# Softmax probabilities turned by crossbar DMA transposes instead of TensorE, and the stack transfers issued from ScalarE

**Trace summary.** How to read it: one execution, slowest core, us unless ns; L and a number is a source line. 1 busy time by engine, 2 the same in 40 slices (tenths; PEclk the granted TensorE clock), 3 DMA queues, 4 the chain that set the end, 5 groups by cost and what they waited for, 6 DMA issues and landing times. The chain is left out here.

```text
span 1533.4 us, 24319 instructions
## 1 busy us (share of the span) xinstructions
PE 1507.2 (98%) x8336; PEld 1104.0 (72%) x8336; DVE 670.0 (44%) x1435; ACT 663.8 (43%) x1367; POOL 350.6 (23%) x250
## 2 busy tenths in 40 slices
PE   7999999999999999999999999999999999999998
PEld 5788888888887788888788885544468854444786
DVE  5777777767774638722133564311210042121012
ACT  5677777777885333223235432311123322111332
POOL 4455455454662333444100000000000000000000
PEclk9999999999999999999999999999999999999999
DMA  8456465464763423233233331222222214222122
GB/s 265 132 144 167 107 159 147 127 176 107 179 187 132 157 83 96 83 124 95 76 97 89 90 90 56 83 68 82 70 67 76 89 55 142 77 80 85 50 74 96
DMA packets 67511, 167.12 MB, mean 109 GB/s; under 512 B 9968, under 2 KB 9968, under 8 KB 67440
## 3 DMA queue, kind: packets, MB, share of 16 engines
q1 hardware_dynamic: 67440, 166.18, 37.1%
HBM read 124.19 MB, written 8.39 MB: 86 GB/s over the span
## 5 line engine op out<-in xcount | busy, mean ns | idle before, releaser
L1688 PE MATMUL f_bank<-x2t_hi,gu 128*128 128x512 f16 x896 | 339.6, 379 | 1.1 <-PEq L1234 1.1
L1688 PE MATMUL f_bank<-x2t_lo,gu 128*128 128x512 f16 x896 | 339.6, 379 | 0.0
L610 PE MATMUL proj<-t_hi,w_hi 128*128 128x512 f32 x432 | 185.4, 429 | 8.1 <-DVE t_lo L485 8.1
L610 PE MATMUL proj<-t_lo,w_hi 128*128 128x512 f32 x432 | 171.2, 396 | 0.0
L610 PE MATMUL proj<-t_hi,w_lo 128*128 128x512 f32 x432 | 170.7, 395 | 0.0
L286 POOL TENSOR_TENSOR w_lo<-w_raw,w_hi 128x1024 fp32r<-128x1024 f32 x53 | 127.8, 2412 | 169.8 <-ACT w_hi L341 169.8
L1688 PEld LDWEIGHTS f_bank<-x2t_hi,gu 128*128 128x128 f16 x896 | 87.7, 98 | 106.8 <-issue 1.8
L1688 PEld LDWEIGHTS f_bank<-x2t_lo,gu 128*128 128x128 f16 x896 | 87.7, 98 | 105.1
L1731 PE MATMUL f_bank<-wd,h_hi 128*128 128x512 f32 x416 | 162.2, 390 | 0.0
L1731 PE MATMUL f_bank<-wd,h_lo 128*128 128x512 f32 x416 | 161.9, 389 | 0.0
L1598 DVE SCALAR_TENSOR_TENSOR gated<-f_bank,gated 128x512 f32<-128x512 f32 x56 | 38.7, 692 | 246.3 <-PE f_bank L1688 246.3
(11 more groups left out here) (150 smaller groups left out, 2534.8 us busy)
## 6 DMA issues: line engine op xcount, KB each, us to landing
stack<-qk SPq DMA_DIRECT2D x256, 128.0 KB, 2.4
gu<-in_gate_up SPq DMA_DIRECT2D x56, 512.0 KB, 3.5
w_raw<-in_wqkv SPq DMA_DIRECT2D x48, 512.0 KB, 4.8
dw_raw<-in_dense SPq DMA_DIRECT2D x42, 512.0 KB, 3.5
ctx_raw<-in_ctx SPq DMA_DIRECT2D x64, 256.0 KB, 2.7
wd_raw<-in_down SPq DMA_DIRECT2D x56, 256.0 KB, 2.6
x_raw<-in_x_t SPq DMA_DIRECT2D x16, 256.0 KB, 4.0
att_t_scratch<-att_t SPq DMA_DIRECT2D x16, 256.0 KB, 5.0
```

The costliest lines, as they stand in the source:

```text
L610: last = nc.tensor.matmul(proj[(par + kind) % 2][:, :], w_half[a][:, kind, c, :], x_half[b][:, batch, c, :], start=(n % (3 * C) == 0), sto ...
L1688: last = nc.tensor.matmul(bank[:, :], gu[:, p, g, c, :], x2t_half[half][:, b, c, :], start=(c == 0 and half == HI), stop=(c == C - 1 and h ...
```

**Old kernel.**

| What | us |
|---|---|
| time, median of 3 runs | 1535.53 (1534.77 to 1536.83) |
| the profiled execution's span | 1533.4 |
| PE busy over the span | 1507.2 (98%) |
| VectorE busy | 670.0 (44%) |
| ScalarE busy | 663.8 (43%) |
| GpSimd busy | 350.6 (23%) |

**Task.**

```python
qkv = jnp.einsum('bsd,od->bso', x, w_qkv) + b_qkv
q, k, v = jnp.split(qkv, 3, axis=-1)          # each to (B, S, 32, 32)
scores = jnp.einsum('bqhd,bkhd->bhqk', q, k) * scale
scores = scores + alibi[None, :, None, :]
scores = jnp.where(causal[None, None, :, :], scores, jnp.float32(-1000000000.0))
attn = jax.nn.softmax(scores, axis=-1)
out = jnp.einsum('bhqk,bkhd->bqhd', attn, v).reshape(B, S, D)
return jnp.einsum('bsd,od->bso', out, w_out) + b_out
```

**Change tried.** The probabilities are split into two fp16 halves where they lie, before they are turned: ScalarE copies the high half in one instruction of 1280 columns per head, VectorE subtracts for the low half. One DMA transpose per head, issued by SyncE, turns both halves (20 blocks of 128x128), in place of ten TensorE transposes. The scale of 2^15 moves into the bias of the exponential. The 16 stack transfers of a unit are issued from ScalarE, in the last slot of the step, between the copy of one head's high half and the exponentials of the next. The score pieces get three PSUM banks in place of two, the product with v gets two. In SBUF, x_raw and qk move to the top of the area; the first fetch of the next stage waits for the last scores as well.

```diff
-PROB_UP = 2.0 ** 15
+PROB_UP_LN = 15.0 * math.log(2.0)
...
+KEY_BLOCKS = HEAD_COLS // P
...
-    pt_half = [sb("pt_hi", [P, 2, HEAD_COLS], fp16), sb("pt_lo", [P, 2, HEAD_COLS], fp16)]
+    p_half = sb("p_half", [P, 2, 2, HEAD_COLS], fp16)
+    pt_half = sb("pt_half", [P, 2, 2, KEY_BLOCKS, P], fp16)
...
-        score = [bank("score0"), bank("score1"), None]
-        flip = [bank("flip0"), bank("flip1"), None]
-        score[2], flip[2] = score[0], flip[0]
-        o_ps = bank("o_ps")
+        score = [bank(f"score{k}") for k in range(3)]
+        o_ps = [bank("o_ps0"), bank("o_ps1")]
...
+            def turn_probs(s, j):
+
+                h, slot = (s - 1) * HG + j - 1, (j - 1) % 2
+                sp.wait_ge(p_done, h + 1)
+                sp.sem_inc(sp_passed, 1)
+                wait(sp, o_done, h - 1)
+                sp.sem_inc(sp_passed, 1)
+                sp.dma_start(pt_half[:, slot, :, :, :].rearrange("p a k q -> p (a k) q"),
+                             p_half[:, slot, :, :].rearrange("p a n -> p (a n)"),
+                             transpose=True).then_inc(pt_in[slot], 16)
...
+                if has(s, -2):
+                    turn_probs(s, 0)
                 if works(s, 1):
                     load_w(s + 1, V)
...
-                if has(s, 0):
-                    wait(sp, qk_done, s * 2 + 2)
-
-                    wait(sp, scored, (s - 1) * HG * 3)
-                    for j in range(HG):
-                        for r in range(4):
-                            a, b = r // 2, 2 + r % 2
-                            rows, to = slice(HD * j, HD * j + HD), slice(HD * r, HD * r + HD)
-                            sp.dma_start(stack[to, par, j, :, :].bitcast(fp32),
-                                         qk[rows, a:b + 1:b - a, :].bitcast(fp32)).then_inc(stacked[j], 16)
+                if has(s, -1):
+                    turn_probs(s, 1)
+                    turn_probs(s, 2)
+                if has(s, -1):
+                    turn_probs(s, 3)
...
                     if has(s, -1 if j else -2):
-                        h = (s - 1) * HG + j - 1
-                        for k, (lo, hi) in enumerate(PIECE_AT):
-                            act.wait_ge(flipped, h * 3 + k + 1)
...
+                        h, slot = (s - 1) * HG + j - 1, (j - 1) % 2
+                        act.wait_ge(exp_done, h + 1)
+
+                        if not (isinstance(h, int) and h < 2):
+                            act.wait_ge(pt_in[slot], ((s - 1) * 2 + (j - 1) // 2) * 16)
+                        nc.scalar.activation(p_half[:, slot, HI, :], probs[:, slot, :], ACT.Copy).then_inc(p_hi_done, 1)
+                    if j == 3 and has(s, 0):
+                        act.wait_ge(qk_done, s * 2 + 2)
+                        act.sem_inc(act_passed, 1)
+                        wait(act, scored, (s - 1) * HG * 3)
+                        for head in range(HG):
+                            stack_head(s, par, head)
...
+            def stack_head(s, par, j):
+                for r in range(4):
+                    a, b = r // 2, 2 + r % 2
+                    rows, to = slice(HD * j, HD * j + HD), slice(HD * r, HD * r + HD)
+                    act.dma_start(stack[to, par, j, :, :].bitcast(fp32),
+                                 qk[rows, a:b + 1:b - a, :].bitcast(fp32)).then_inc(stacked[j], 16)
...
-            def pt_lo(h, j, k):
-                lo, hi = PIECE_AT[k]
-                dve.wait_ge(pt_hi_done, h * 3 + k + 1)
-                nc.vector.scalar_tensor_tensor(out=pt_half[LO][:, (j - 1) % 2, lo:hi], in0=flip[k][:, 0:hi - lo],
-                                               scalar=PROB_UP, in1=pt_half[HI][:, (j - 1) % 2, lo:hi],
-                                               op0=ALU.mult, op1=ALU.subtract).then_inc(pt_done, 1)
+            def p_lo(h, slot):
+                dve.wait_ge(p_hi_done, h + 1)
+                nc.vector.tensor_tensor(p_half[:, slot, LO, :], probs[:, slot, :], p_half[:, slot, HI, :],
+                                        ALU.subtract).then_inc(p_done, 1)
...
-                wait(pe, biased, h * 3 + (1 if k == 2 else 0))
+                wait(pe, biased, h * 3 + k - 2)
...
-                    if flips:
-                        flip_piece(h - 1, (j - 1) % 2, 0)
-                        flip_piece(h - 1, (j - 1) % 2, 1)
...
-                    if flips:
-                        flip_piece(h - 1, (j - 1) % 2, 2)
                     project_next(6)
...
-                        pe.wait_ge(pt_done, (h - 2) * 3 + 3)
+                        pe.wait_ge(pt_in[head % 2], ((s - 1) * 2 + (j - 2) // 2 + 1) * 16)
...
-                        wait(pe, o_sum_done, h - 2)
+                        wait(pe, o_sum_done, h - 3)
```

More of the change, by code:

```diff
@@ L23 @@
 from contextlib import ExitStack
+import math
 B, T, D = 2, 512, 1024
@@ L70, in wait, with attention @@
         engine.wait_ge(semaphore, count)
-def attention(nc, sem, place, at, at_rest, consts, qkv_bias, x_half, dense_fetch, dram):
+def attention(nc, sem, place, at, at_rest, at_top, consts, qkv_bias, x_half, dense_fetch, dram):
     fp32, fp32r = mybir.dt.float32, mybir.dt.float32r
@@ L92, in sb @@
         return t
-    x_raw = sb("x_raw", [P, XR, T], fp32)
     w_raw = sb("w_raw", [P, 3, C, P], fp32)
+    bias_tile = sb("bias_tile", [P, 2, T], fp32)
     w_half = [sb("w_hi", [P, 3, C, P], fp32r), None]
+    v_t = sb("v_t", [P, T], fp32)
+    v_rest = sb("v_rest", [P, TB, HG, HD], fp32)
     at = at_rest
     w_half[LO] = sb("w_lo", [P, 3, C, P], fp32r)
-    qk = sb("qk", [P, 4, T], fp32r)
     stack_at = at
@@ L105, in attention @@
     y_early, _ = place("y_early", [P, EARLY, T], fp32, stack_at)
-    v_t = sb("v_t", [P, T], fp32)
     v = sb("v", [P, 2, TB, HG, VP, HD], bf16)
-    v_rest = sb("v_rest", [P, TB, HG, HD], fp32)
-    bias_tile = sb("bias_tile", [P, 2, T], fp32)
     probs = sb("probs", [P, 2, HEAD_COLS], fp32)
-    pt_half = [sb("pt_hi", [P, 2, HEAD_COLS], fp16), sb("pt_lo", [P, 2, HEAD_COLS], fp16)]
+    p_half = sb("p_half", [P, 2, 2, HEAD_COLS], fp16)
+    pt_half = sb("pt_half", [P, 2, 2, KEY_BLOCKS, P], fp16)
     top = sb("top", [P, 2, TB], fp32)
@@ L120, in attention @@
     zero = sb("zero", [P, 1], fp32)
+    assert at <= at_top, (at, at_top)
+    at = at_top
+    qk = sb("qk", [P, 4, T], fp32r)
+    x_raw = sb("x_raw", [P, XR, T], fp32)
     ident = consts[:, IDENT:IDENT + P]
@@ L145, in attention @@
     exp_done = sem("exp_done")
-    flipped = sem("flipped")
-    pt_hi_done = sem("pt_hi_done")
-    pt_done = sem("pt_done")
+    p_hi_done = sem("att_p_hi_done")
+    p_done = sem("att_p_done")
+    pt_in = [sem(f"pt_in{k}") for k in range(2)]
+    sp_passed = sem("sp_passed")
+    act_passed = sem("act_passed")
     o_done = sem("o_done")
@@ L197, in attention @@
         proj = [bank("proj0"), bank("proj1")]
-        score = [bank("score0"), bank("score1"), None]
-        flip = [bank("flip0"), bank("flip1"), None]
-        score[2], flip[2] = score[0], flip[0]
-        o_ps = bank("o_ps")
+        score = [bank(f"score{k}") for k in range(3)]
+        o_ps = [bank("o_ps0"), bank("o_ps1")]
         misc = bank("misc")
-        o_parts = o_ps[:, 0:TB * VP * HD].rearrange("p (b x c) -> p b c x", b=TB, x=VP)
+        o_parts = [o[:, 0:TB * VP * HD].rearrange("p (b x c) -> p b c x", b=TB, x=VP) for o in o_ps]
         misc_v = misc[:, :].rearrange("p (b h c) -> p b h c", b=TB, h=HG)
@@ L273, in step @@
                     sp.wait_ge(w_done, 3 * UNITS + EARLY)
+                    sp.wait_ge(biased, HEADS * 3)
                     dense_fetch.start(sp)
@@ L389, in step @@
                         wait(act, att_stored, (s - 2) * 16)
-                        nc.scalar.activation(att_t[:, :], misc[:, :], ACT.Copy, scale=1.0 / PROB_UP).then_inc(att_t_done, 1)
+                        nc.scalar.activation(att_t[:, :], misc[:, :], ACT.Copy).then_inc(att_t_done, 1)
                     if has(s, -1 if j else -2):
-                        h = (s - 1) * HG + j - 1
-                        for k, (lo, hi) in enumerate(PIECE_AT):
-                            act.wait_ge(flipped, h * 3 + k + 1)
[L395 to L411, removed]
@@ L412, in step @@
+                    if j == 1 and has(s, 0):
+                        qk_hi(s, Q)
+                    if j == 0 and has(s, -1):
+                        v_first(s, par)
+                        v_second(s, par)
                     if j == 2 and has(s, 0):
@@ L500, in bias_scores @@
                     dve.wait_ge(bias_done, h + 1)
-                    wait(dve, flipped, (h - 1) * 3)
                 dve.wait_ge(scored, h * 3 + k + 1)
@@ L540, in step @@
                             wait(dve, att_done, ((s - 1) if j == 3 else (s - 2)) * 2 + head // 2)
-                        nc.vector.tensor_reduce(o_sum[:, head % 2, :, :], o_parts, mybir.AxisListType.X,
+                        nc.vector.tensor_reduce(o_sum[:, head % 2, :, :], o_parts[head % 2], mybir.AxisListType.X,
```

(18 more changed lines are left out.)

**After the run.** Change in run time: +13.2%.

| | time, us | profiled span, us |
|---|---|---|
| before | 1536.18 median of 4 | 1533.4 |
| after | 1737.85 median of 4 (1735.97 to 1740.81) | 1737.1 |
| ratio | 1.1317, 95% interval 1.1301 to 1.1333 | |

The kernel is 201.7 us slower. All of it is in the attention stage: the first product of the next stage starts at 496 us before and at 701 us after. The 40 slices of the span after the change show TensorE's busy tenths and its granted clock in tenths: the stage now fills 16 slices, in 15 of them TensorE is at 6 to 7 tenths, and the clock is no longer full there.

A forecast was written before the change was run, and what follows sets the result against it. ScalarE was to become the bound: 30.5 us per attention unit, 2.8 above today's 27.7, plus about 1 of waits; 4 us by 16 units is 64 us, less some at the ends, on 1535.5, giving 1590 us, range 1475 to 1700.

The forecast's parts named there:

- the direction: Whole kernel: slower by over 0.2%, chance 0.75; within 0.2%, chance 0.03.
- ScalarE's work: Attention stage, per unit of four heads: 21.3 us, about 1 us less after one copy replaces three evictions per head.
- issues hold it: Sixteen stack issues per attention unit hold ScalarE's single instruction stream for 10.2 us, raising its need to 30.5 us.
- The strongest way to the other side: Attention: issues hardly delay ScalarE; TensorE paces at 22 us per unit, 1445 or about 1470 us; chance of faster 0.22.
- how much waiting is left beside that: Attention: about 1 us per unit for waits between ScalarE and TensorE, added to ScalarE's 30.5 us.
- the turns: Attention: turning transfers move 2.6 MB per unit, about 10 us beside 16 us of other traffic; DMA engines nearly full.
- TensorE's gain of 5.7 us per unit: Attention: 40 turns per unit at 0.142 us leave TensorE, so a unit could fall from 27.7 to 22.0 us.

**Why the time rose by three times what was predicted.**

**The main cause is where the stack transfers are issued.** In the kernel before, with only these issues moved from SyncE to ScalarE and TensorE still turning the probabilities, the time is 1733 us, 197 us over before; the full change is 202 us over. With the full change but these issues given back to SyncE the time is 1618 us, 120 us less. How that cost comes about shows best in the kernel with the issues moved alone: while ScalarE issues and then catches up, TensorE stands for 9.4 us of a unit, and it is busy for another 30.9 us of it. The two parts of the change do not add up: the turns with their new order cost 83 us by themselves and 4 to 5 us on top of the issues. The traces fit a simple reading of this, which no run tests alone: the 12 us in which ScalarE stands give the transfers time to land (DMA share 0.76 from 100 to 500 us with the issues on ScalarE, 0.94 without).

**Right: the direction, ScalarE's work, and that issues hold it.** The prediction said that ScalarE would set the pace, with 20.3 us of work and 10.2 us of issues per unit of four heads. It measured 20.2 us of work. That ScalarE alone sets the pace holds only in part: it worked or was held for 32.3 us of 40.6 us and waited for VectorE in the rest. The strongest way to the other side, that issues hardly hold ScalarE's arithmetic up, did not occur. Only the one instruction right before the issues, a copy of 1.26 us, ran during 16 of them; the next one started when the last issue was done.

**Wrong: how much waiting is left beside that.** This is the step that failed. The prediction took ScalarE's 6.4 us of idle time per unit as room that the issues would fill first, and allowed 1 us for new waits, so a unit was ScalarE's own sum and little else. Per unit, in us (the last column is one unit; ten average 40.3 us):

| | predicted | measured, full change | measured, issues moved alone |
|---|---|---|---|
| ScalarE's work | 20.3 | 20.2 | 21.2 |
| held by the issues | 10.2 | 12.1 | 10.2 |
| other waits | 1 | 8.2 | 7.8 |
| unit | 31.5 | 40.6 | 39.2 |

The prediction rounded its own rise to 4 us per unit and 64 us in all; it was 12.9 us per unit. ScalarE's idle time was never room. In the kernel before it consisted of short waits (79 for TensorE's turned blocks from 100 to 500 us, 70.0 us in all, none over 1.8 us), and TensorE, for which ScalarE waited, was busy for 398.7 us of these 400 us. TensorE can only use the time of the block if it has work that does not need ScalarE, and it had little: with the issues moved alone it was busy for 4.1 us of the 10.4 us of the batch. In that kernel, from 100 to 500 us (ten units), TensorE waited 67.0 us for the exponentials and 26.5 us for stack transfers, and VectorE 115.8 us for the evictions. After the block TensorE still had the rest of its own work to do and was busy without a gap, so ScalarE had the same short waits for it, and they were paid on top. Its matmuls also took longer: 30.9 us of busy time per unit against 27.7 us for the same work, at a granted clock of 0.87 against 1.00. So of the 12.6 us by which a unit grew on average, 9.4 us are TensorE standing and an estimated 3.2 us its lower clock, of which the prediction had nothing.

In the full change other waits replaced them, 8.2 us per unit. ScalarE copies the high half, VectorE subtracts the low half (1.5 us), and only then finishes the maxima for which ScalarE waits 2.5 to 2.9 us, twice a unit; once a unit it waits 2.8 us for VectorE's rest of v. Part of this is not the order. Once a unit the negated maxima took 2.1 us in place of 0.17 us, and once the low half 2.6 us in place of 1.5 us, each time while GpSimd split weights, 3.0 us of VectorE's time in all. With the low half moved behind the maxima neither occurred, and the time fell by 32 us; no run tells the two apart.

**Mis-sized: the issues.** 13.2 us for 16 in the full change, where SyncE took 10.2 us before, and 10.3 to 11.8 us on ScalarE when nothing was turned and TensorE did the turns. With a plain transfer in place of the turn the batch still took 12.5 us, so turning accounts for less than 1 us of the growth; what the rest is no run isolates.

**Mis-sized, but of little weight here: the turns.** The prediction priced them like today's transfers, 10 us of the DMA engines per unit. The share of 0.94 in a unit of 32.6 us (issues on SyncE) is 30.6 us; the share before, 0.54 in 27.7 us, is 15.0 us; the difference, about 16 us per unit for 2.6 MB, is the estimate of what turning costs. The full change gives the same (0.76 of 40.5 us). It did not set the time: with plain transfers instead the full change took 1728 us, 10 us less.

The Trainium skill, DMA: Bandwidth & Descriptors, section "Issuing engines are not separate DMA queues", says that starting DMAs from several engines saves only the time the sequencer needs to start them, "which is usually small relative to the DMA itself". For these transfers of 128 KB this case's trace has 0.64 us of the queue for an issue and 2.4 us from its start to landing, so the issue is about a quarter and not small beside the transfer; and with the issues moved alone 16 of them held ScalarE's arithmetic for 10.2 us. The measurement decides.

**Where TensorE's gain of 5.7 us per unit went.** Its turns are gone (8336 matmuls before, 7696 after), but with the turns gone TensorE was never the bound again: it was busy for 64 of 100 us in the full change and 81 with the issues on SyncE. Nor did it get less busy: from 100 to 500 us of the full change it was busy for 272 us, 27.5 us per unit at a granted clock of 0.83, where 27.7 us at full clock were needed before with the turns. With the issues on SyncE the fourth turn of a unit stood behind 10.7 us of stack issues (its data were ready at 316.7 us, it was issued at 324.2 us), and TensorE waited 4.6 us for it. Moving the low half later to free the maxima made that kernel 11 us slower: the turns then started later, and TensorE's waits for turned tiles from 100 to 500 us rose from 57.6 to 83.2 us.

**What to carry to other kernels.**

Before you move DMA issues to a computing engine, count their time on the queue as work of that engine: batch after batch, 16 issues of 0.64 us are a stall of 10 us. Idle time of an engine is only room for such a block if the engine that sets the pace can go on working meanwhile. Here TensorE had about 4 us of work that did not need ScalarE; then it stood, and afterwards it still had most of its own 27.7 us of work to do, part of it at a lower clock. So look at how far the busiest engine gets without the one that you hold up before you subtract idle time. The 16 issues spread over the four slots, in blocks shorter than that, were not run, so whether this avoids the loss stays open.

**What the runs showed of the hardware.**

The 2.6 MB of a unit occupied the DMA engines for an estimated 16 us when turned (above) and 7 us when copied plainly (0.70 of 31.4 us, less the 15.0 us of the other traffic): about 165 and 375 GB/s. The page after counts 165,888 packets under 512 B more than before, for 41.9 MB, close to 256 B each. The Trainium skill, Advanced Engine Details and Errata, section "X-Bar Transpose (TRN2)", expects about 90% of the bandwidth of plain copies; here it was under half of it. One turning transfer held SyncE's queue for at least 2.9 us, median 3.1 us, and landed after 4.9 us; the plain one of the same size held it for 0.49 us. The trace of the full change:

```profile
L252 SPq DMA_TRANSPOSE pt_half<-p_half x39: 2937/3091/3858, 103.0 to 494.0; - x39
...
DMA to landing us min/median/max: 4.9/4.9/8.7
```

Some instructions of VectorE and GpSimd did not run side by side. A VectorE instruction of 0.17 us that began 0.3 us after GpSimd's split of the weights (2.39 us) took 2.11 us and ended within 0.02 us of it. The subtraction of the low half, which reads both of its operands from SBUF, took 2.60 us in place of 1.49 us where it began 1.1 us after such a split. In the kernel before the low half took one operand from PSUM, and two of them (512 columns each) that began 0.4 us after a split took 1.29 us, as they did without one. No run changes the form of an instruction and nothing else, so what decides it is not shown.

TensorE's clock fell when it stood still. In the full change, from 307.6 to 311.0 us, after TensorE had been busy for only 1.1 us of the 4.8 us before, the granted clock was 0.53, near the lower of its two levels (1.2 GHz), and a projection matmul took 0.63 us; from 328.3 to 330.0 us, after TensorE had worked without a stop from 319.8 us on, it was 1.00 (2.4 GHz) and the same matmul took 0.39 us. What this costs shows where the matmuls were the same: with only the issues moved, TensorE was busy for an estimated 3.2 us more per unit than before.

```profile
307.60:311.00 3.40, 3.40 (x11) 2.54 (x9) 1.39 (x6) 0.00 (x0) 0.00 (x0) 0.53 1.19 214
...
328.30:330.00 1.70, 1.70 (x10) 1.40 (x9) 1.24 (x5) 1.64 (x2) 1.62 (x3) 1.00 0.75 130
```
